# A weight copy in DRAM cut in three parts, and half of the first moves of k issued from a second engine

### Which function is being tuned?

```python
# x: (8, 512, 256) f32, 16 heads of 64, all in float32
h = layernorm(x) * ln_scale + ln_bias
q = (h @ w_down_q.T  @ w_up_q.T) ; k = (h @ w_down_kv.T @ w_up_k.T) ; v = (h @ w_down_kv.T @ w_up_v.T)
q, k = rope(q), rope(k)                       # per head, even and odd entries rotated
attn = softmax(q @ k.T / sqrt(64))
x = layernorm(x + (attn @ v) @ w_out.T + x)   # residual inside and outside
h = silu(x @ w1.T * s1) * (x @ w2.T * s2)     # the weights w are -1, 0 or 1 times a factor
h = gelu(h @ h1.T * sh1) ; h = gelu(h @ h2.T * sh2)
x = layernorm(x + h @ w3.T * s3)
```

### What was edited?

The one copy of an eighth of the weights at the start of each sequence becomes three DMAs of 1024, 1024 and the remaining columns of that eighth, each issued right behind a unit's moves; the wait before the network's weights are loaded counts 24 copies and not 8. In the prologue the eight moves of the first group's k with `e` = 1 are issued by ACT, behind its wait for the low part of k, and SP issues the other eight.

```diff
--- before.py
+++ after.py
@@ -402,19 +402,22 @@
             ops.tensor_tensor(hl[:, :, 1, :], rm[:, 0:2, :], hl[:, :, 0, :].bitcast(F32),
                                     ALU.subtract).then_inc(rope_lo, 1)
 
+        def move_parts(eng, w, slot, parts, j, which, signal):
+
+            for e in which:
+                for half in range(2):
+                    r0 = 64 * half + 32 * e
+                    rows = parts[32 * j:32 * j + 32, e].rearrange("r a s -> r (a s)").bitcast(F32)
+                    if w == 0:
+                        eng.dma_start(q_st[r0:r0 + 32, slot, :].bitcast(F32),
+                                      rows[:, half * S:(half + 1) * S]).then_inc(signal, 16)
+                    else:
+                        eng.dma_start(k_st[r0:r0 + 32, slot].rearrange("r a s -> r (a s)").bitcast(F32),
+                                      rows).then_inc(signal, 16)
+
         def attention_sync(sp):
             def move_head(w, slot, parts, j, signal):
-
-                for e in range(2):
-                    for half in range(2):
-                        r0 = 64 * half + 32 * e
-                        rows = parts[32 * j:32 * j + 32, e].rearrange("r a s -> r (a s)").bitcast(F32)
-                        if w == 0:
-                            sp.dma_start(q_st[r0:r0 + 32, slot, :].bitcast(F32),
-                                         rows[:, half * S:(half + 1) * S]).then_inc(signal, 16)
-                        else:
-                            sp.dma_start(k_st[r0:r0 + 32, slot].rearrange("r a s -> r (a s)").bitcast(F32),
-                                         rows).then_inc(signal, 16)
+                move_parts(sp, w, slot, parts, j, range(2), signal)
 
             def moves(b, w, g):
 
@@ -451,14 +454,18 @@
                 move_head(0, 0, hl, 0, head_placed[0])
                 move_head(0, 1, hl, 1, head_placed[1])
                 sp.wait_ge(rope_lo, 2)
-                move_head(1, 0, hl_0, 0, head_placed[0])
-                move_head(1, 1, hl_0, 1, head_placed[1])
+                for j in (0, 1):
+                    move_parts(sp, 1, j, hl_0, j, (0,), head_placed[j])
                 for j in (2, 3):
                     move_head(0, j, hl, j, head_placed[j])
-                    move_head(1, j, hl_0, j, head_placed[j])
+                    move_parts(sp, 1, j, hl_0, j, (0,), head_placed[j])
                 sp.wait_ge(rope_lo, 3)
                 for j in range(GH):
                     move_head(0, GH + j, hl_1, j, placed[0][1])
+
+            def copy_w(b, i):
+                first, past = 1024 * i, min(1024 * i + 1024, WF_COLS // NB)
+                sp.dma_start(w_copy_v[b][:, first:past], wf_v[b][:, first:past]).then_inc(w_copied, 16)
 
             def load_w(parts):
                 for i in parts:
@@ -493,14 +500,16 @@
                 sp.dma_start(s3_sb[:], s3).then_inc(sc_loaded, 16)
 
             def body(b, first=False, last=False):
-                sp.dma_start(w_copy_v[b], wf_v[b]).then_inc(w_copied, 16)
                 if not first and not last:
 
                     sp.wait_ge(chunk_seen, LOOKS * b + 1)
                     load_xn(b + 1)
                 moves(b, 1, 1)
+                copy_w(b, 0)
                 moves(b, 0, 2)
+                copy_w(b, 1)
                 moves(b, 1, 2)
+                copy_w(b, 2)
                 moves(b, 0, 3)
                 if not first:
                     store_x1(b - 1)
@@ -523,7 +532,7 @@
 
             def load_weights():
 
-                sp.wait_ge(w_copied, 16 * NB)
+                sp.wait_ge(w_copied, 3 * 16 * NB)
 
                 sp.wait_ge(s_ready, 2 * H * NB)
                 load_w((0, 1, 2))
@@ -801,6 +810,8 @@
                                          ACT.Copy).then_inc(v_hi_done, 1)
 
                 act.wait_ge(rope_lo, 2)
+                for j in range(GH):
+                    move_parts(nc.scalar, 1, j, hl_0, j, (1,), head_placed[j])
                 act.wait_ge(rope_add, 3)
                 nc.scalar.activation(hl_1[:, :, 0, :].bitcast(F32R), rm_1[:, 0], ACT.Copy).then_inc(rope_hi, 1)
                 for e, ps in enumerate((ps_v, ps_m)):
```

### Where does the old version spend its time?

The page is one execution under the profiler, slowest core; times in us unless marked ns, Lnnn a source line. Parts: engine busy times, 40 slices in busy tenths (PEclk is TensorE's granted clock), DMA queues, the critical chain, the costliest instruction groups (busy, mean ns, idle before and its releaser), DMA issues.

```text
span 1830.7 us, 25223 instructions
## 1 busy us (share of the span) xinstructions
PE 1724.0 (94%) x8513; PEld 1368.8 (75%) x8513; DVE 1150.3 (63%) x2082; ACT 1236.4 (68%) x2494; POOL 696.3 (38%) x500
## 2 busy tenths in 40 slices
PE   5799999999999999999999959899999999999997
PEld 3567767777777777767777747688888888888886
DVE  6677887887887887887887758434242433334142
ACT  3688888888888888888888858434344443434342
POOL 2576666676676667666667640000000000000000
PEclk8899999999999999999999989999999999999999
DMA  5544454454464464454464460600000000000000
GB/s 163 139 113 115 125 137 114 124 138 114 125 144 108 124 148 109 123 145 108 118 150 108 116 163 21 253 12 1 24 23 1 23 1 24 0 24 14 10 12 13
DMA packets 72337, 161.37 MB, mean 88 GB/s; under 512 B 18576, under 2 KB 32144, under 8 KB 70544
## 3 DMA queue, kind: packets, MB, share of 16 engines
q1 hardware_dynamic: 72208, 159.74, 33.8%
HBM read 50.61 MB, written 19.92 MB: 39 GB/s over the span
## 4 chain that ended last, share of the span: by engine, by line
PE 61%; SPq 15%; DVE 6%; DMA 6%; ACT 5%; issue 4%; POOL 3%; ACTq 0%; DVEq 0%
PE bank L1203 32%; SPq L413 8%; SPq L416 7%; PE ps_t L632 5%; PE ps_s L619 5%; PE ps_v L645 4%; PE ps_m L591 3%; PE bank_y L1203 3%; PE ps_v L646 3%; DMA xn<-x 3%; POOL hl L402 3%; DVE pt_lo L865 2%; PE ps_m L578 2%; DMA k_st<-hl 2%; ACT pt_hi L738 2%
## 5 line engine op out<-in xcount | busy, mean ns | idle before, releaser
L865 DVE TENSOR_TENSOR pt_lo<-ps_t,pt_hi 128x512 fp32r<-128x512 f32 x512 | 344.0, 685 | 144.7 <-ACT pt_hi L738 141.4
L738 ACT ACTIVATE pt_hi<-ps_t 128x512 fp32r<-128x512 f32 x512 | 298.6, 599 | 91.0 <-PE ps_t L632 62.6
L729 ACT ACTIVATE ex<-ps_s,negmax 128x512 f32<-128x512 f32 x512 | 348.0, 691 | 8.7 <-DVE negmax L859 8.0
L632 PE MATMUL ps_t<-ident,ex 128*128 128x128 f32 x2048 | 312.2, 275 | 12.1 <-DVE pt_lo L865 9.1
L632 PEld LDWEIGHTS ps_t<-ident,ex 128*128 128x128 f32 x2048 | 248.5, 141 | 91.5 <-DVE pt_lo L865 25.9
L859 DVE TENSOR_REDUCE negmax<-ps_s 128x2 f32<-128x1024 f32 x256 | 311.1, 1215 | 2.0 <-PE ps_s L619 2.0
L619 PE MATMUL ps_s<-k_st,q_st 128*128 128x512 f32 x1024 | 299.6, 415 | 2.7 <-DMA k_st<-v_st 2.7
L1309 ACT ACTIVATE whole<-bank,sc 128x512 f32<-128x512 f32 x128 | 88.1, 688 | 281.7 <-PE bank L1203 281.7
L645 PE MATMUL ps_v<-pt_hi,v_st 128*128 128x512 f32 x512 | 244.3, 477 | 23.1 <-DVE pt_lo L865 21.7
L402 POOL TENSOR_TENSOR hl<-rm,hl 128x1024 fp32r<-128x1024 f32 x61 | 146.7, 2404 | 233.4 <-ACT hl L761 233.4
L1203 PE MATMUL bank<-act_b,w_r 128*128 128x512 f32 x1024 | 233.4, 389 | 0.0
(11 more groups left out here) (151 smaller groups left out, 2410.0 us busy)
## 6 DMA issues: line engine op xcount, KB each, us to landing
k_st<-hl SPq DMA_DIRECT2D x496, 128.0 KB, 2.4
q_st<-hl SPq DMA_DIRECT2D x496, 64.0 KB, 2.0
w_dram<-wf SPq DMA_DIRECT2D x8, 1408.0 KB, 6.6
xn<-wf SPq DMA_DIRECT2D x16, 512.0 KB, 3.7
w_r<-w_dram SPq DMA_DIRECT2D x2, 4096.0 KB, 16.0
xn<-x SPq DMA_DIRECT2D x8, 512.0 KB, 7.4
xr<-x SPq DMA_DIRECT2D x8, 512.0 KB, 4.1
x_dram<-xr SPq DMA_DIRECT2D x8, 512.0 KB, 3.2
```

The lines of the kernel that those rows point to most:

```text
L632: ins = nc.tensor.transpose(ps_t[:, kt % 2, t * P:(t + 1) * P], ex[:, h % 2, t, kt * P:(kt + 1) * P], ident[:])
L729: nc.scalar.activation(ex[:, h % 2, t, :], ps_s[:, t, :], ACT.Exp, bias=negmax[:, h % 2, t:t + 1], accum_out=rsum[:, h, t:t + 1]).then_inc ...
L738: nc.scalar.activation(pt_hi[:, kt % 2, :], ps_t[:, kt % 2, :], ACT.Copy).then_inc(pt_hi_done, 1)
L865: nc.vector.tensor_tensor(pt_lo[:, kt % 2, :], ps_t[:, kt % 2, :], pt_hi[:, kt % 2, :].bitcast(F32), ALU.subtract).then_inc(pt_lo_done, 1)
```

### What were the times without the change?

| what | value |
|---|---|
| time, median of 3 runs | 1833.92 us (1832.92 to 1834.81) |
| the profiled execution: its time, its span | 1832.61 us, 1830.7 us |
| busy: PE, ACT, DVE, POOL | 1724.0, 1236.4, 1150.3, 696.3 us |
| chain that ended last, by engine | PE 61%; SPq 15%; DVE 6%; DMA 6%; ACT 5% |
| moves of k from `hl`, issue to landing, median | 2.4 us (x496, 128 KB) |
| weight copies, issue to landing, median | 6.6 us (x8, 1408 KB) |
| longest wait of PE between 34 and 80 us | 6.42 us, before the transposes that begin at 77.21 us |

### Faster or slower?

New time over old: 0.993, so faster.

| | before | after |
|---|---|---|
| time, median | 1833.42 us (1832.42 to 1834.81) | 1821.51 us (1818.69 to 1824.12) |
| ratio | | 0.993, 95% interval 0.9911 to 0.9948 |
| span of the profiled execution | 1830.7 us | 1819.7 us |
| PE busy | 1724.0 us | 1721.1 us |
| loads of xn, issue to landing, median over sequences 1 to 6 | 7.5 us | 4.1 us |

The kernel became 11.9 us faster. PE is busy for only 2.9 us less, so what went is nearly all waiting. The timeline of SP after the change, 26 to 130 us, answers to the earlier trace rows: 16 moves of q, then at once 16 of k, then the first part of the copy.

What follows compares the result with a forecast made beforehand. PE was taken as the limit through the attention, with SP's back-to-back issues exposed at the start of sequence 0. Terms 4.8 + 0.5 + 0.7 = 6.0 us less gave 1828.0 us, between 1825.0 and 1832.5.

Steps and rivals of the forecast that it cites:

- The start of sequence 0: Start of sequence 0: k's moves land near 67 us, before ACT asks at 70.1; its 4.81 us wait goes.
- The eight issues on ACT, said to be nearly free: Prologue: eight issues cost ACT 5.1 us if priced as on SP, falling into its 5.30 us idle before 38.27 us.
- Head 0, which the forecast had a microsecond earlier: Prologue: head 0's k lands about a microsecond earlier, which may give up to 1 us more through POOL's rotation.
- the list that was to be 5.7 us shorter: SP, start of sequence 0: eight issues (5.1 us) and the copy's (0.6 us) leave from ahead of k's moves.
- The later sequences, sized at 0.7 us in all: Later sequences: copy moves into SP's pause; DVE hardly waits for xn, so 0 to 0.2 us for each of seven.

### Why was the prediction right in its direction and wrong in its size?

The forecast was 1828.0 us, between 1825.0 and 1832.5; the kernel took 1821.51 against 1833.42 us.

The main cause of the measured outcome is the place of the weights' copy in SP's list. With the copy issued behind the first moves of k and every move still issued by SP, the kernel took 1824.13 us (copy in three parts) and 1823.70 us (in one piece) against 1832.07 us for the kernel before beside them: 7.9 and 8.4 us less, where the whole change gave 11.9. The copy had cost in two places: beside the first moves of k in sequence 0, and ahead of the load of xn, the next sequence's input, in sequences 1 to 6.

- **The start of sequence 0.** The forecast let SP reach the moves of k 5.7 us earlier, let ACT's wait of 4.81 us for them vanish, and counted 5.3 us. That the copy slowed these moves was right: in the traces of the three kernels with the copy beside them they landed in 5.1 to 5.5 us in the median, in the three with the copy behind them in 2.4 us. The wait did vanish, and at the first pair of heads (the first of the 64 operations by which DVE ends a pair) the kernel was 5.06 us ahead. That this comes so near to 5.3 is partly luck: two of its parts were wrong, as the next two points show.
- **The eight issues on ACT, said to be nearly free.** This step failed. They were to cost ACT 0.63 us each and fill an idle time of 5.30 us; they took 7.29 us, 0.91 us each, and pushed ACT's next work from 38.27 to 40.80 us. Head 0, which the forecast had a microsecond earlier, came later: PE's first scores began at 38.61 instead of 37.84 us, and DVE's first maximum at 40.70 instead of 39.03. SP too was slowed: the list that was to be 5.7 us shorter began its moves of k at 56.79 instead of 60.09 us, 3.3 us. (The 16 moves of q ahead of the copy had taken 0.67 us each, not 0.63; that slip is small beside the rest.) With the moves on ACT alone the kernel took 1829.35 us in the median of ten runs, 2.7 us less: on balance the shorter list gave more than the issues cost.
- **What made up for it.** The forecast left out TensorE's clock. Before, PE stood still for 6.42 us until 77.21 us, and the granted clock of the stretch behind was 0.50, the lower level, 1.2 GHz; after, PE's wait there was 1.49 us and the clock was 1.00, 2.4 GHz. The windows before and after (from:to, length, busy time of PE, PEld, DVE, ACT and POOL, granted clock, DMA share, GB/s):

```profile
75.00:80.00 5.00, 2.79 (x8) 1.75 (x8) 2.61 (x4) 3.98 (x9) 3.98 (x3) 0.50 0.06 15
```

```profile
75.00:80.00 5.00, 4.99 (x30) 3.80 (x31) 3.20 (x5) 3.59 (x9) 5.00 (x5) 1.00 0.43 100
```

  PE went on 4.20 us earlier, at 73.01 instead of 77.21 us. From there to the first pair's operation it took 4.33 instead of 5.19 us, and so the lead grew to 5.06 us.
- **The later sequences, sized at 0.7 us in all.** This is the term that made the forecast miss. In the trace they gave 6.92 us, of which 4.29 has a shown cause. The forecast said that DVE hardly waits for xn; the waits of the kernel before have 4.7 us for it, six times, and the launch loses about as much, because the normalization's statistics stand in DVE's order ahead of a low part that PE's next product needs. The trace after gains the 4.29 us between the last pair of heads of a sequence and the first of the next, at exactly the six ends where that wait stood, each by about its length. With the load of xn issued ahead of the copy and nothing else changed, the wait was gone, the same six ends gained 3.98 us, and the kernel took 1828.48 us, 3.6 us less than 1832.07. With the copy in its old place and only the moves on ACT changed, these ends gained nothing; that trace lost 1.68 us at them.
- **What stays open.** In the trace another 2.63 us came from inside the sequences. Half of it, 1.33 us, was won at one pair of heads in sequence 5, where the traces of the four other kernels are ahead of the kernel before too, by 0.50 to 1.30 us, also with the copy in its old place; so that part looks like a delay of this one execution of the kernel before, and not like a gain of the change. No cause is shown for the rest, and runs of the changed kernel differ by 5.4 us among themselves.

The two halves of the change add up within that scatter: 7.9 us for the copy alone and 2.7 us for the moves on ACT alone make 10.6 us, where the whole change gave 11.9 us against the kernel before in the same runs. Cutting the copy in three is not seen to be a cause: in one piece behind the moves of k it gained as much.

On the moves on ACT, the Trainium skill, in "DMA: Bandwidth & Descriptors", section "Issuing engines are not separate DMA queues", states that DMAs started by different engines run on the same 16 DMA engines, and that starting them from several saves only the sequencer's time. The trace agrees: between 35 and 40 us the DMA engines were busy for a share of 0.99 after the change and 0.93 before, and moved 1.02 MB after and 1.03 MB before; the moves of k that ACT issued landed in 3.8 us, where SP's had taken 2.4.

### What carries over to other kernels?

A large copy that nobody waits for soon belongs into the issuer's pauses, behind the small transfers and loads that somebody does wait for: here it drew out the landing of the load behind it from 4.1 to 7.5 us, and of the moves beside it from 2.4 to 5.4. A wait of an engine that is busy for only 63% of the span is not free when the next thing in its program order feeds the engine that sets the time: look at what stands behind the wait before counting it as nothing. Issues moved to a second engine are to be priced with both engines issuing at once, here 0.91 us each on ACT, and not with the 0.63 us that SP took alone.

### What was not expected of the hardware?

The time of an issue is not a constant. SP's moves of k from 33.47 us on took 0.59 to 0.60 us each before, with SP alone issuing and the DMA engines busy for 0.93 of the time between 35 and 40 us. With SP and ACT issuing at once and a share of 0.99, single issues took up to 1.41 us on ACT (the chain of the kernel after, from 28 us):

```profile
34.75 0.61 ACTq L415
...
35.39 1.18 ACTq L415
...
36.60 1.41 ACTq L415
...
38.04 1.32 ACTq L415
...
39.39 0.62 ACTq L415
```

A full load of the DMA engines does not explain this by itself: from 60.1 to 71.0 us in the kernel before, beside the copy, they were busy for 0.96 of the time and moved 271 GB/s, and SP alone issued 16 moves in 10.89 us, 0.68 us each. So the load is not shown to be the whole of it; the other difference is that two engines issue at once, and no run separates the two.

And one DMA from DRAM to DRAM of 1,408 KB, issued 0.6 us ahead of a load of 512 KB by the same engine, drew that load's landing out from 4.1 to 7.5 us in the median and to 8.6 us at the most. With the two issues exchanged and nothing else, the load landed in 4.1 us again.
